# Order of the last two indexer groups: third group's scores before the fourth group's queries

**Trace summary.** The page is one execution under the profiler, slowest core; times in us unless marked ns, Lnnn a source line. Parts: engine busy times, 40 slices in busy tenths (PEclk is TensorE's granted clock), DMA queues, the critical chain, the costliest instruction groups (busy, mean ns, idle before and its releaser), DMA issues.

```text
span 300.1 us, 4927 instructions; the slowest of 8 cores (296.2 to 300.1 us)
## 1 busy us (share of the span) xinstructions
PE 267.3 (89%) x1662; PEld 205.3 (68%) x1662; DVE 202.0 (67%) x526; ACT 152.9 (51%) x385; POOL 135.2 (45%) x129
## 2 busy tenths in 40 slices
PE   1998998995999999999998987786999989999983
PEld 1988997685587878768665764455887977646462
DVE  0006688989799998989653567875764259933664
ACT  1024448585575757564583346564762206886310
POOL 0003036983545555452242169994761027990001
PEclk9999999797799999999999999797999989999999
DMA  7999989969545848257461039000050890000001
GB/s 213 304 317 267 337 242 332 205 206 275 207 125 183 280 114 303 90 189 259 95 174 20 0 86 296 26 1 5 0 172 5 120 139 7 8 2 2 0 0 70
DMA packets 20916, 42.60 MB, mean 142 GB/s; under 512 B 2212, under 2 KB 9190, under 8 KB 20123
## 3 DMA queue, kind: packets, MB, share of 16 engines
q1 hardware_dynamic: 20074, 41.38, 47.7%
q10 hardware_dynamic: 817, 0.91, 1.8%
HBM read 39.63 MB, written 0.58 MB: 134 GB/s over the span
## 4 chain that ended last, share of the span: by engine, by line
PE 52%; DVE 20%; DMA 7%; ACT 6%; issue 5%; POOL 4%; SPq 3%; ACTq 0%; DVEq 0%; POOLq 0%
DMA scale_parts<-in_gsc 5%; PE PS L530 5%; PE PS L475 4%; PE PS L465 4%; PE PS L560 3%; PE PS L832 3%; PE PS L545 2%; PE PS L787 2%; PE PS L817 2%; DMA qs<-qlo 2%; DVE gmax L1663 2%; ACT prob L1075 2%; PE PS L578 2%; PE PS L415 2%; PE PS L580 2%
## 5 line engine op out<-in xcount | busy, mean ns | idle before, releaser
L1821 POOL TENSOR_TENSOR prob<-prob,rsum 128x512 f32<-128x512 f32 (+1 forms) x16 | 25.6, 1597 | 37.5 <-DVE rsum L1497 37.4
L1075 ACT ACTIVATE prob<-prob,nmax 128x128 f32<-128x128 f32 (+1 forms) x64 | 28.3, 445 | 10.6 <-DVE nmax L1490 10.6
L530 PE MATMUL PS<-kT,qT 128*128 128x128 f32 (+1 forms) x128 | 24.7, 336 | 3.7 <-DVE nmax L1490 2.3
L1812 POOL TENSOR_TENSOR qT<-r 64x512 f32<-64x512 f32 x16 | 20.5, 1279 | 14.8 <-DVE r L1478 13.6
L530 PEld LDWEIGHTS PS<-kT,qT 128*128 128x128 f32 x128 | 19.3, 191 | 11.2 <-issue 9.9
L1083 ACT ACTIVATE pT<-PS 128x512 f32<-128x512 f32 (+1 forms) x16 | 13.0, 812 | 22.4 <-PE PS L545 22.3
L1663 DVE TENSOR_REDUCE gmax<-PS 128x2 f32<-128x512 f32 x32 | 20.0, 683 | 4.7 <-PE PS L787 4.6
L1772 POOL TENSOR_TENSOR rstd<-stat,minus_half 128x1 f32<-128x1 f32 x8 | 4.4, 555 | 40.8 <-DVE stat L1378 40.8
L680 PE MATMUL PS<-x1h,ints 128*128 128x256 f16 x80 | 20.0, 289 | 2.8 <-DVE gate L1597 1.3
L1490 DVE CUSTOM_DVE_ANT_0 prob<-PS,mask 128x128 f32<-128x128 f32 (+1 forms) x64 | 18.9, 352 | 1.3 <-PE PS L530 1.0
L681 PE MATMUL PS<-x1l,ints 128*128 128x256 f16 x80 | 19.6, 284 | 0.0
(11 more groups left out here) (234 smaller groups left out, 761.0 us busy)
## 6 DMA issues: line engine op xcount, KB each, us to landing
wt_o<-in_o_w SPq DMA_DIRECT2D x8, 1024.0 KB, 8.0
zrep<-zeros SPq DMA_DIRECT2D x11, 384.0 KB, 5.6
ints<-in_qpack SPq DMA_DIRECT2D x11, 384.0 KB, 7.4
wq_i<-in_wq_i SPq DMA_DIRECT2D x4, 1024.0 KB, 13.8
wt_qn<-in_qnT SPq DMA_DIRECT2D x8, 512.0 KB, 7.2
wt_pe<-in_q_pe_w SPq DMA_DIRECT2D x8, 256.0 KB, 10.1
gsh<-scales SPq DMA_DIRECT2D x1, 1408.0 KB, 10.8
gsl<-scales SPq DMA_DIRECT2D x1, 1408.0 KB, 7.4
```

The source lines that it names most:

```text
L530: m = pe.matmul(bank[:, h, 0:nk], qT[c % 3][:, h, j * P:(j + 1) * P], keys, start=True, stop=True)
L1075: ins = act.activation(p, p, ACT.Exp, bias=nmax[i % 3][:, h:h + 1], scale=-1.0, accum_out=psum_[i % 3][:, h:h + 1])
L1812: pool.tensor_tensor(qT[p % 3][KVR:P, 2 * hp:2 * hp + 2, :], r1[u % 2][KVR:P], r2[u % 2][KVR:P], ALU.subtract if u < SWAPPED else ALU.add) ...
L1821: pool.tensor_tensor(p, p, rsum[i % 3][:].unsqueeze(2).broadcast_to([P, HC, nk]), ALU.mult).then_inc(sem("prob"), 1)
```

**Timings so far.**

| | before |
|---|---|
| time, median of 3 runs | 300.97 us (300.01 to 327.19) |
| the profiled execution's own time | 301.45 us |
| its span (slowest core) | 300.1 us |
| TensorE (PE) busy | 267.3 us, 89% |
| VectorE (DVE) busy | 202.0 us, 67% |
| ScalarE (ACT) busy | 152.9 us, 51% |
| GpSimd (POOL) busy | 135.2 us, 45% |

**Task.**

```python
iq = (hidden_states @ idx_wq_w).reshape(b, s, IDX_H, IDX_D)      # 16 heads of 128
ik = hidden_states @ idx_wk_w
iw = hidden_states @ idx_weights_w * IDX_H ** (-0.5)
idx_scores = einsum('bqn,bnqk->bqk', iw, relu(einsum('bqnd,bkd->bnqk', iq, ik))) * IDX_D ** (-0.5)
idx_scores = where(causal, idx_scores, -inf)
_, topk_idx = top_k(idx_scores, 128)
...
scores = (q_nope @ k_nope.T + rope(q_pe) @ rope(k_pe).T) * QKD ** (-0.5)
attn = softmax(where(mask, scores, -inf))
```

**Modification.** On TensorE the scores of the third group (`head_scores(0, 2)`) move ahead of the queries of the fourth (`queries(0, 3)`). On ScalarE the third group's ReLUs and the high part of the first rotary weight (`scalar_fold_pe(0)`) move ahead of the copy of the fourth group's queries. No operation is added or removed.

```diff
@@ -447,8 +447,8 @@
         latents_T(0)
         latents_T(1)
         head_scores(0, 1)
+        head_scores(0, 2)
         queries(0, 3)
-        head_scores(0, 2)
         head_scores(0, 3)
         tensor_fold_q(0, (sem("latT"), NT))
         tensor_fold_q(1, (sem("iqT"), 3))
@@ -1039,9 +1039,9 @@
         latents_T(1)
         relus(1)
         store_zeros()
-        queries(3)
         relus(2)
         scalar_fold_pe(0)
+        queries(3)
         relus(3)
         scalar_fold_q(0)
         scalar_fold_q(1)
```

**Effect.** Slower: a run takes 1.0% more time than it did.

The changed kernel took 304.0 us (median of 6 runs, 302.34 to 316.14) against 300.95 us before (6 runs): a ratio of 1.0100, with a 95% interval of 1.0058 to 1.0142. The profiled execution took 303.45 us.

The account below looks back on a forecast made before the run. The prediction took TensorE's unbroken work from 29.60 to 44.8 us as the bound. Gain 0 and cost 0.65 us, less up to 0.1, gave about +0.5 us: 301.4 us, range 299.7 to 303.0.

Parts of the forecast that it names:

- TensorE idles about 0.65 us behind the fourth group's queries: After those queries' last product, 0.05 us and ScalarE's 0.60 us copy pass with nothing else queued on TensorE.
- VectorE loses its 1.81 us wait but gets another: Before its last eight additions VectorE no longer idles 1.81 us, but waits for the fourth group's scores, winning only 0.4 us.
- The projection starts later by 0.65 us, less up to 0.1: TensorE reaches the first query projection near 44.0 us instead of 43.36; the old order also waited for VectorE at 43.30.
- The delay passes on: ScalarE's turned copies and GpSimd's 1.29 us rotations hang on the first query projection, so its later start carries through.
- That is the whole cost, so +0.5 us in the end: Sum on the path: gain 0, cost 0.65 us, less up to 0.1, about +0.5 us for the kernel.
- the way to 307.5 us: Later starts cost TensorE its clock for longer, some 6 us lost; chance 0.02 for over 2% slower.

Follow-up runs that it names:

- the delay alone: The kernel before, in its old order, with 14 filler products instead of 9 ahead of the first query projection: ratio 1.0082 (1.0055 to 1.0109).
- the delay undone: The changed kernel with 4 filler products instead of 9 ahead of the query projections, new order and idle stretch kept: ratio 1.0012 (0.9971 to 1.0053).

**Why the prediction was wrong.**

The prediction said: TensorE bounds this stretch, the new order saves VectorE a wait but makes TensorE wait for ScalarE's copy, the first query projection starts about 0.5 us later, the delay passes on, and the kernel takes 301.4 us, 299.7 to 303.0. It took 304.0, with a ratio of 1.0100 (1.0058 to 1.0142).

- *TensorE idles about 0.65 us behind the fourth group's queries.* Right: 0.69 us on every core of the changed kernel.
- *VectorE loses its 1.81 us wait but gets another.* Right: it waits 1.38 us, one group later.
- *The projection starts later by 0.65 us, less up to 0.1.* Near, and 0.1 too much: 0.43 us, counted from the latents' last transpose (14.03 to 14.46 us).
- *The delay passes on.* Right on a core that kept its clock: core 0, at 0.991, took 266.4 us from that transpose to the end before and 266.8 after.
- *That is the whole cost, so +0.5 us in the end.* This step failed. It took a delay for its own length and put the clock that TensorE loses behind it at nothing inside the sum. The later start costs 2.5 to 3 us of the slowest core.

The main cause is the later start, not the order and not the idle time, and as far as the runs show, TensorE's clock is what makes it cost more than its own length. With the old order and five more filler products, so that the projections started 0.5 us later and nothing else changed, the kernel took 1.0082 of the time before (1.0055 to 1.0109). With the new order and its idle stretch kept but five fillers fewer, so that the start moved back, it took 1.0012 (0.9971 to 1.0053). With the idle stretch filled by products instead, two runs took 303.31 and 303.68 us. The mean granted clock over all cores and runs was 0.984 and 0.988 in two sets of runs of the kernel before, 0.980 in the changed one, 0.979 with the delay alone and 0.984 with the delay undone, while cores that kept 0.99 or more took 296.9 to 297.7 us in all five sets. Over all the kernels run, the four with the later start have 0.979 to 0.981 and those with the earlier start 0.984 to 0.988. That the later start costs is shown by adding it and by taking it away; that it costs by the clock rests on these means, which differ by 0.0035 between two sets of one kernel, and not on a place in a trace.

How 0.45 us become 2.5 to 3 is read from the cores. The metric is the slowest of eight. The mean core lost 1.1 us (299.23 against 298.16 us, the latter over 30 runs of before), and the slowest core stood 3.4 us above the mean where it had stood 2.0: together 2.5 us. That is also what lies between the mean times, 303.9 and 301.5 us over the same runs; the rest of the 3 us is the lower level of before in the first comparison (mean 300.5 us, five runs). A core that loses the clock in one or two more stretches of 3.4 us decides the time. Some of these stretches have nothing to do with the later start: one of the two slowest cores in the changed kernel's profile, and both in that with the delay alone, lost the clock at 30 to 33 us, ahead of anything that was edited.

The prediction did name the clock, as the way to 307.5 us with a chance of 0.02 for over 2%. It named the right mechanism and took it as all or nothing: some 6 us or none. The traces showed it to come in small portions, which fall inside the 2% and outside the range. The profile of before held the warning: its cores had clocks from 0.966 to 0.992 with one and the same program, and from the last transpose to the end core 2 (0.966) took 270.8 us where core 0 (0.991) took 266.4, so the clock alone was worth more than the change.

What stays open: why a start 0.45 us later makes the falls likelier. The cores have the same waits in the same order, and the falls differ from core to core, so the length of a wait alone doesn't decide. The Trainium skill, in "TensorE: Matmul & The Clock Gate", section "What's actually happening", says that the window in which the chip watches TensorE's activity is free-running and "doesn't reset when your kernel starts". By that rule the moment at which a core's wait comes has a part in it, and the trace agrees so far: in one execution of the kernel before, waits of 1.46 and 1.49 us for the same product, ending at 53.62 us on core 6 and 53.49 us on core 0, were followed by a clock of 0.81 and of 1.00 (51 to 60 us). No run here shows why the moments should be worse 0.45 us later rather than merely different. Nor is it settled which waits carry the loss: with the one at 53 us filled, the clock stayed full from 51 to 64 us, but 5 of 8 cores stood at 0.76 from 68 to 82 us, and the ratio of 1.0049 (1.0003 to 1.0096) can't be told from 1.0100.

**What to carry to other kernels.**

Where TensorE's chain is unbroken, a copy that was hidden behind other products is worth its full length once the products move ahead of it; count that first, before the wait that the move saves another engine. Then read the granted clock of every core, not of the slowest alone: if the cores of one profile differ by more than the change is worth, a shift of half a microsecond can move the time by 2.5 to 3, as here, and the range has to hold that. A filler count is a cheap test: some products more in the old order, some fewer in the new one, and the delay is parted from the reordering.

**What the runs showed of the hardware.**

- The same wait of 1.46 to 1.49 us near 53 us was followed in the next few us by half the clock for 3.4 us on 2 of 8 cores in one profile of the kernel before (two more fell from 60 us on), and on none in another profile of the same kernel.
- Half a microsecond of delay, made by five more filler products, raised the time by 0.82% (0.55 to 1.09) and went with a mean granted clock over all cores of 0.979, against 0.984 and 0.988 in two sets of runs of the kernel before.
- TensorE's wait for the second half of the latents, at 28 to 32 us, differs from core to core. Over all eight profiles, waits of 1.97 to 3.04 us were followed by half the clock for 3 us and more on 7 of 8 cores, and waits of 0.34 to 1.85 us on none of 17. On the seven, the first projection starts 15.4 to 17.2 us behind the last transpose, where the others have 13.9 to 14.6.
- Keeping TensorE busy through a wait kept its clock there and not further on: in the changed kernel filled at 53 us, the clock was 1.00 on all 8 cores up to 64 us and 0.76 from 68 to 82 us on 5 of them. In the kernel before the same fillers left 7 of 8 cores at 1.00 up to 64 us and brought nothing (1.0026, 0.9999 to 1.0054).
- VectorE's adds took 2.11 us for four in both kernels, but eight of them took 5.22 and 5.23 us, about 1 us more than twice that. In both, GpSimd's subtraction into the same weight's low part (`Wql`, 1.3 to 1.5 us) ran during the eight. That it slows them wasn't tested.
